# A four-layer graph network on one core: where the one-hot banks are built, and when a layer's first two parts are loaded

### What does this kernel compute?

```python
e = edge_attr @ enc_edge_w + enc_edge_b            # once
# each layer, z being the (normalised) node features:
msg = relu(z[src] + e) + 1e-7
m = msg * t
ex = exp(m - segment_max(m, dst)[dst])
alpha = ex / (segment_sum(ex, dst)[dst] + 1e-16)
agg = segment_sum(msg * alpha, dst)
out = mlp(z + agg)                                  # 64 -> 128 -> 64, layer norm between
h = h + out
```

### Which lines change?

In layer 0 only the first 17 banks (chunks 4 to 36) are built and used; the chunks 38 to 48 gather all of their columns there. Layer 1 loads these 17 banks and builds, uses and stores the last six. Layers 2 and 3 load all 23, as before. The load of a layer's first bank (both parts) is issued on ScalarE's queue after chunk 0's messages and exponents and chunk 1's penalties instead of before chunk 0.

```diff
+EARLY = 17
...
+def one_hot_bank(layer, c):
+    n = CHOSEN.index(c) if c in CHOSEN else None
+    return None if layer == 0 and n is not None and n >= EARLY else n
+
+
+def built_in(layer, n):
+    return layer == (0 if n < EARLY else 1)
...
+def gathered_tiles(layer, c):
+    return tiles(c) if one_hot_bank(layer, c) is None else BANK // P
...
+                if n >= EARLY:
+                    sp.wait_ge(z_split, 2)
...
-                    if layer == 0:
+                    if layer == 1 and c == 0:
+                        for n in range(EARLY, min(EARLY + 2, NB1H)):
+                            load_bits(n)
+                    if layer < 2:
                         for part in range(len(PARTS)):
-                            n = one_hot_bank(c + 2 + (part == 0))
-                            if n is not None:
+                            n = one_hot_bank(layer, c + 2 + (part == 0))
+                            if n is not None and built_in(layer, n):
                                 store_part(n, part)
...
-                if layer > 0:
-                    pe.wait_ge(hot_landed[part], 16 * ((layer - 1) * NB1H + n + 1))
+                if not built_in(layer, n):
+                    pe.wait_ge(hot_landed[part], 16 * (loads_before(layer, n) + 1))
                 for i in range(*PARTS[part]):
-                    if layer == 0:
+                    if built_in(layer, n):
                         pe.wait_ge(built, n * PIECES_1H + i + 1)
...
             for layer in range(LAYERS):
-                if layer > 0:
-                    for part in range(len(PARTS)):
-                        load_part(layer, 0, part)
                 for c in range(NCH):
...
                     if layer > 0:
                         for part in range(len(PARTS)):
-                            n = one_hot_bank(c + 2 - part)
-                            if n is not None and n + 1 < NB1H:
+                            n = -1 if c == 0 else one_hot_bank(layer, c + 2 - part)
+                            if n is not None and n + 1 < NB1H and not built_in(layer, n + 1):
                                 load_part(layer, n + 1, part)
...
                     softmax_sums(layer, c)
+                    n = one_hot_bank(layer, c + 3)
+                    if n is not None and built_in(layer, n):
+                        build_masks(n)
+                        build_part(layer, n, 0)
+                    n = one_hot_bank(layer, c + 2)
+                    if n is not None and built_in(layer, n):
+                        build_part(layer, n, 1)
                     if layer == 0:
-                        if one_hot_bank(c + 3) is not None:
-                            build_masks(one_hot_bank(c + 3))
-                            build_part(one_hot_bank(c + 3), 0)
-                        if one_hot_bank(c + 2) is not None:
-                            build_part(one_hot_bank(c + 2), 1)
```

More of the change, by code:

```diff
@@ L68, in first_tile, with banks_before, loads_before @@
     return SKIP if c == 0 else 0
[L71 to L76, removed]
+def one_hot_bank(layer, c):
[3 more added lines that the diff above has]
+    return layer == (0 if n < EARLY else 1)
+def banks_before(layer, n):
+    return n if layer == 0 else EARLY + (layer - 1) * NB1H + n
+def loads_before(layer, n):
+    return n if layer == 1 else EARLY + (layer - 2) * NB1H + n
+def gathered_tiles(layer, c):
+    return tiles(c) if one_hot_bank(layer, c) is None else BANK // P
 def part_of(i):
@@ L84, in keep_chunks @@
     return range(b * KEEP_CHUNKS, min((b + 1) * KEEP_CHUNKS, NCH))
-GATHERS_BEFORE = [[0] for _ in range(SLOTS)]
-for _c in range(NCH):
-    GATHERS_BEFORE[_c % SLOTS].append(GATHERS_BEFORE[_c % SLOTS][-1] + HALVES * (gathered_tiles(_c) - first_tile(_c)))
+GATHERS_UP_TO = []
+for _g in range(LAYERS * NCH):
+    _c = _g % NCH
+    GATHERS_UP_TO.append((GATHERS_UP_TO[_g - SLOTS] if _g >= SLOTS else 0) + HALVES * (gathered_tiles(_g // NCH, _c) - first_tile(_c)))
 assert NCH % SLOTS == 0 and NT % GB == 0 and SUB * P == NB1H * BANK_COLS
@@ L368, in _ @@
                         loaded += 1
-                    if layer == 0:
+                    if layer == 1 and c == 0:
+                        for n in range(EARLY, min(EARLY + 2, NB1H)):
+                            load_bits(n)
+                    if layer < 2:
                         for part in range(len(PARTS)):
-                            n = one_hot_bank(c + 2 + (part == 0))
-                            if n is not None:
+                            n = one_hot_bank(layer, c + 2 + (part == 0))
+                            if n is not None and built_in(layer, n):
                                 store_part(n, part)
-                        n = one_hot_bank(c + 2)
-                        if n is not None and n + 2 < NB1H:
+                        n = one_hot_bank(layer, c + 2)
+                        if n is not None and built_in(layer, n) and n + 2 < (EARLY if layer == 0 else NB1H):
                             load_bits(n + 2)
@@ L436, in _ @@
                     settle()
-                    for n in range(first_tile(c) * HALVES, gathered_tiles(c) * HALVES):
+                    for n in range(first_tile(c) * HALVES, gathered_tiles(layer, c) * HALVES):
                         col = c * KT * HALVES + n
@@ L485, in add_by_one_hot @@
                 x = X[(layer * NCH + c) % XS]
-                n = one_hot_bank(c)
+                n = one_hot_bank(layer, c)
                 if part == 0 and n == 0:
                     pe.wait_ge(z_split, layer + 1)
-                if layer > 0:
-                    pe.wait_ge(hot_landed[part], 16 * ((layer - 1) * NB1H + n + 1))
+                if not built_in(layer, n):
+                    pe.wait_ge(hot_landed[part], 16 * (loads_before(layer, n) + 1))
                 for i in range(*PARTS[part]):
-                    if layer == 0:
+                    if built_in(layer, n):
                         pe.wait_ge(built, n * PIECES_1H + i + 1)
@@ L504, in add_rows @@
                 s = g % SLOTS
-                pe.wait_ge(gathered[s], 16 * (layer * GATHERS_BEFORE[s][-1] + GATHERS_BEFORE[s][c // SLOTS + 1]))
-                for k in range(gathered_tiles(c)):
+                pe.wait_ge(gathered[s], 16 * GATHERS_UP_TO[g])
+                for k in range(gathered_tiles(layer, c)):
                     last = nc.tensor.matmul(X[g % XS][:, k * P:(k + 1) * P], gath[s][:, k * P:(k + 1) * P], ident[:, :],
@@ L543, in _ @@
                     add_rows(layer, c)
-                    if one_hot_bank(c + 1) is not None:
+                    if one_hot_bank(layer, c + 1) is not None:
                         add_by_one_hot(layer, c + 1, 1)
@@ L547, in _ @@
                         edge_product(layer, c + 2)
-                    if one_hot_bank(c + 2) is not None:
+                    if one_hot_bank(layer, c + 2) is not None:
                         add_by_one_hot(layer, c + 2, 0)
@@ L611, in load_part @@
                 a, b = PARTS[part]
-                act.wait_ge(used, (layer * NB1H + n - 1) * PIECES_1H + b)
-                if layer == 1:
-                    act.wait_ge(hot_stored[part], 16 * NB1H)
+                act.wait_ge(used, (banks_before(layer, n) - 1) * PIECES_1H + b)
+                if layer <= 2:
+                    act.wait_ge(hot_stored[part], 16 * (EARLY if layer == 1 else NB1H))
                 act.dma_start(one_hot[:, a:b].bitcast(f32), one_hot_dram[n * P:(n + 1) * P, a:b].bitcast(f32)).then_inc(hot_landed[part], 16)
@@ L877, in build_masks, with build_part @@
                                        bit_words[:, :].unsqueeze(2).broadcast_to([P, GB, BW]), ALU.bitwise_and))
-            def build_part(n, part):
+            def build_part(layer, n, part):
                 a, b = PARTS[part]
                 if n > 0:
-                    dve.wait_ge(used, (n - 1) * PIECES_1H + b)
+                    dve.wait_ge(used, (banks_before(layer, n) - 1) * PIECES_1H + b)
                     dve.wait_ge(hot_stored[part], 16 * n)
@@ L1030, in _ @@
                     softmax_sums(layer, c)
-                    if layer == 0:
-                        if one_hot_bank(c + 3) is not None:
-                            build_masks(one_hot_bank(c + 3))
-                            build_part(one_hot_bank(c + 3), 0)
-                        if one_hot_bank(c + 2) is not None:
-                            build_part(one_hot_bank(c + 2), 1)
+                    n = one_hot_bank(layer, c + 3)
+                    if n is not None and built_in(layer, n):
+                        build_masks(n)
+                        build_part(layer, n, 0)
+                    n = one_hot_bank(layer, c + 2)
+                    if n is not None and built_in(layer, n):
+                        build_part(layer, n, 1)
+                    if layer == 0:
                         if c in PREP_CHUNKS:
```

### What does the profiler show before the change?

One profiled execution on the slowest core, in us unless ns is written; L12 is line 12 of the kernel. 1 busy time (PEld: TensorE's weight loads), 2 busy tenths in 40 slices (PEclk: granted clock), 3 DMA queues, 4 the chain that ended last, 5 costly groups with the idle time before them and its releaser, 6 DMA issues. The chain is left out here.

```text
span 3688.4 us, 43542 instructions
## 1 busy us (share of the span) xinstructions
PE 2460.4 (67%) x16532; PEld 1283.0 (35%) x16532; DVE 2926.5 (79%) x2624; ACT 1523.9 (41%) x1675; POOL 2534.3 (69%) x2621
## 2 busy tenths in 40 slices
PE   3676776777327777777444778778732787787843
PEld 2333333333213333333232434334321343443423
DVE  6999999999647778887756778778864687887876
ACT  2333333444324444444423444444432444444442
POOL 5777776777257777777547777777744777777752
PEclk6888878898558989998657888889955889998975
DMA  5788888888337889999625888988843788898961
GB/s 155 228 256 241 247 237 218 244 257 232 78 96 211 257 244 256 251 257 256 157 82 133 246 250 248 251 251 245 233 88 88 213 245 245 249 260 246 254 155 36
DMA packets 1038194, 774.17 MB, mean 210 GB/s; under 512 B 912794, under 2 KB 931743, under 8 KB 1014368
## 3 DMA queue, kind: packets, MB, share of 16 engines
q1 hardware_dynamic: 933296, 446.69, 48.1%
q10 hardware_dynamic: 19872, 226.11, 16.9%
q0 software_dynamic: 84816, 98.59, 11.1%
HBM read 478.68 MB, written 292.44 MB: 209 GB/s over the span
## 5 line engine op out<-in xcount | busy, mean ns | idle before, releaser
L439 POOL DMA_INDIRECT gath<-z_table,idx x2488 | 2411.8, 969 | 927.4 <-issue 771.8
L497 PE MATMUL X<-one_hot,z_parts 128*64 128x512 fp8e5 x13800 | 1694.4, 409 | 214.3 <-DVE one_hot L885 214.3
L497 PEld LDWEIGHTS X<-one_hot,z_parts 128*64 128x64 bf16 x13800 | 813.2, 118 | 1106.4 <-issue 274.3
L507 PE MATMUL X<-ident,gath 128*128 128x128 f32 x1248 | 242.4, 349 | 758.2 <-DMA gath<-z_table,idx 758.2
L603 ACT ACTIVATE decay<-X 128x1024 f32<-128x1024 f32 (+1 forms) x204 | 207.2, 1016 | 1114.7 <-DVE X L793 1106.6
L591 ACT ACTIVATE msg<-X,edge_bias 128x1024 f32<-128x1024 f32 (+1 forms) x204 | 225.1, 1103 | 794.7 <-PE X L507 794.7
L774 DVE STREAM_TRANSPOSE rows_all<-state_all 128x1024 f32<-128x1024 f32 (+1 forms) x408 | 501.8, 1230 | 7.1
L507 PEld LDWEIGHTS X<-ident,gath 128*128 128x128 f32 x1248 | 193.9, 181 | 868.3 <-DMA gath<-z_table,idx 811.5
L803 DVE TENSOR_TENSOR_SCAN state_all<-decay,state_all,X 128x1024 f32<-128x1024 f32 (+1 forms) x204 | 466.3, 2286 | 28.9 <-ACT X L608 28.9
L788 DVE TENSOR_TENSOR_SCAN decay<-X,decay 128x1023 f32<-128x1023 f32 (+1 forms) x204 | 474.6, 2327 | 7.3
L786 DVE TENSOR_TENSOR decay<-decay,top 128x1 f32<-128x1 f32 x204 | 32.2, 158 | 563.2 <-ACT X L593 537.8
(11 more groups left out here) (146 smaller groups left out, 1030.2 us busy)
## 6 DMA issues: line engine op xcount, KB each, us to landing
rows_table<-rows_all SPq DMA_DIRECT2D x804, 256.0 KB
one_hot<-one_hot_dram ACTq DMA_DIRECT2D x69, 1920.0 KB
attr<-attr_t SPq DMA_DIRECT2D x200, 512.0 KB
one_hot<-one_hot_dram ACTq DMA_DIRECT2D x69, 1280.0 KB, 7.8
one_hot_dram<-one_hot SPq DMA_DIRECT2D x23, 1920.0 KB, 10.7
gath<-z_table,idx POOLq DMA_INDIRECT x2488
one_hot_dram<-one_hot SPq DMA_DIRECT2D x23, 1280.0 KB
keep<-keep_dram SPq DMA_DIRECT2D x200, 128.0 KB
```

The costliest lines, as they stand in the source:

```text
L439: pool.indirect_dma_start(out=gath[s][:, n * F:(n + 1) * F], out_offset=None, in_=z_table, in_offset=bass.IndirectOffsetOnAxis(ap=idx[:, c ...
L497: last = nc.tensor.matmul(x[h * F:(h + 1) * F, BANK:CH], z_parts[:, i * GB + k, third, :], one_hot[:, i, k, h * BANK:(h + 1) * BANK], star ...
L507: last = nc.tensor.matmul(X[g % XS][:, k * P:(k + 1) * P], gath[s][:, k * P:(k + 1) * P], ident[:, :], is_transpose=True, start=False, sto ...
```

### What were the times without the change?

| what | value |
|---|---|
| time, median of 3 | 3695.68 us |
| the profiled execution, its time and its span | 3690.26 us, 3688.4 us |
| busy share of the span: PE, PEld, DVE, ACT, POOL | 67%, 35%, 79%, 41%, 69% |
| mean granted TensorE clock of the span | 0.806 |
| gathers (L439), number, mean, all | x2488, 969 ns, 2411.8 us |
| one-hot matmuls (L497), number, mean, all | x13800, 409 ns, 1694.4 us |
| scans L788, L803, L819, mean of one | 2327, 2286, 2284 ns |
| transposes L774; L793; L806, mean of one | 1230; 1216; 1218 ns |
| `one_hot` loads on ACTq | x69 of 1920 KB, x69 of 1280 KB |
| `one_hot_dram` stores on SPq | x23 of 1920 KB, x23 of 1280 KB |

### Did it help?

About level: a run takes 0.46% more time than it did.

The kernel took 3712.73 us, the median of 8 runs (3710.67 to 3714.59), against 3695.64 us (3693.49 to 3698.0, 8 runs) for the kernel before on the same chip: +17.1 us, a ratio of 1.0046 with a 95% interval of 1.0035 to 1.0057. The profiled execution took 3710.65 us, its span is 3708.8 us.

The account below looks back on a forecast made before the run. VectorE and GpSimd were taken as nearly level late in layer 0, GpSimd alone as full in layer 1. Layer 0 +17, layer 1 +19 and layer starts -27 gave +9 us, 3705 us, range 3683 to 3727 us.

Parts of the forecast that it names:

- Layer 0, forecast +17 us: Late in layer 0: 48 more gathers, last gather some 39 us later, 21 us taken up by slack, leaving +17 us.
- Layer 1, forecast +19 us: Last 16 chunks of layer 1: 58 us of building added, VectorE's idle time takes the larger part, leaving +19 us.
- Layer starts, forecast -27 us: Between layers: with the 3.2 MB load behind chunk 0's messages, gathers wait about 9 us less, three times, -27 us.
- The rival: In layer 1: builds vanish wholly in VectorE's idle time, -10 us, 3686 us; faster by over 0.2% had chance 0.22.

### Why was the prediction right?

The main cause of the measured +17.1 us is that the six moved banks cost time in both layers that they touch, more than the moved load gives back. In layer 0 (+24.6 us) VectorE lost the work of building them, but GpSimd, almost as full before (174 of 180 us against VectorE's 178), got 48 more gathers at 1.25 us each. In layer 1 (+20.0 us) VectorE's idle time took up only a part of the building. With the banks moved alone the kernel took 40.6 us more than before; with the first bank's load moved alone it took 21.6 us less; together these make +19.0. With the 48 gathers left out of the kernel after, layer 0 ended 59.4 us earlier. The forecast was 3705 us, +9 us, slower; it was made of three terms, of which only the first was off by more than 1 us (it was 7.6 us too small), and it left out 3.7 us of layers 2 and 3.

- **Layer 0, forecast +17 us, measured +24.6.** The argument was that GpSimd's last gather comes 39 us later and that 21 us of this are absorbed. The first half held: the last gather ended at 988.49 - 33.06 = 955.4 us, before at 963.88 - 47.90 = 916.0, so 39.4 us later. The second half is the term that was mis-sized. The reserve was taken as 47.9 us minus the 27.0 that layer 1 needs from its last gather to its first agg gather, but layer 0 did not get down to layer 1's 27: it needed 33.1 (31.7 to 33.2 in the three other kernels with six banks moved), so the reserve was 14.8 us. One moved bank was enough to use it up: with one bank moved this stretch fell from 49.3 to 34.2 us. (39 - 21 is also 18, not the 17 that the forecast took.) The rows of the end of layer 0, after, show where more than half of the missing 6.1 us lies:

```profile
978.89 0.71 DVE L791 STREAM_TRANSPOSE rows_all<-state_all 128x512 f32<-128x512 f32 x1
...
979.63 4.05 SPq L400 DMA_DIRECT2D rows_table<-rows_all  x4
...
983.73 1.06 SPq L404 DMA_DIRECT2D rows_table<-ends_row  x1
988.49 0.94 POOL L474 DMA_INDIRECT agg<-rows_table,pos_i  x1 [33.06 <-DMA rows_table<-rows_all]
```

VectorE's last transpose ends at 979.60 us and the agg gathers begin 8.9 us later; in the kernel before these 8.8 us were there too (955.06 to 963.88), where layer 1 took 5.4 (1837.71 to 1843.08). Layer 0 stores full rows for its half chunk, 4.05 us of issue for four stores where layer 1 took 2.22, and its last stores land later; no run changed these stores. The other 2.5 us lie between the last gather and VectorE's last operation (24.2 us against 21.6 in layer 1 before). This was to be seen in the trace of before, by comparing the tails of layers 0 and 1 from VectorE's last operation on.

- **Layer 1, forecast +19 us, measured +20.0.** The mechanism was right: the building first fills VectorE's idle time, and what is left lengthens the layer. The forecast gave no working for how much the idle time takes up, so its text does not tell whether 19 was more than a lucky estimate. The trace of before would have given it: from 1617 us to the first agg gather (1843 us), where the building was to go, VectorE waits 39.3 us in all, and 58 - 39 is 19.

```profile
DVE decay L786 <- ACT X L593: 39.3, 14, 6.3
```

The same waits (in all, their number, the longest) in the kernel after (1633 to 1878 us) and with the building left out of it (1633 to 1861 us):

```profile
DVE decay L803 <- ACT X L613: 2.4, 1, 2.4
```

```profile
DVE decay L803 <- ACT X L613: 38.5, 14, 5.5
```

In these stretches VectorE was busy 234.9 us and 181.8 us. Of the 53.1 us of added work 36.1 fell into former waits, and the other 17 are what the building cost: the layer took 824.4 us with it and 807.2 without. The remaining 2.8 of the 20.0 us come with the moved load. The forecast did not see that the building stretches GpSimd's gathers here as well; it had counted that for layer 0 only, at 2.4 us a bank. The last gather of layer 1 ended 777.4 us after the first before (1816.09 - 1038.66) and 792.7 after (1846.67 - 1053.95), and the gathers' busy time rose by as much, from 588.2 to 603.4 us for the same 622 gathers. With the building left out it fell to 590.9: 12.5 us of the stretch are the building's, 2.1 us a bank, and the other 2.7 come from the layer's start (next but one point). But VectorE was full from 1633 us on, so its work ran beside the stretched gathers and these 12.5 us do not come on top of its 17; what the stretch would cost by itself no run shows. The time from the last gather to the first agg gather grew too, from 27.0 to 31.7 us, and was 27.0 again without the building.

- **Layer starts, forecast -27 us, measured -27.8.** The last z store landed in 2.4 us instead of 11.3 and the waits for it fell by about 9 us three times. The Trainium skill, "DMA: Bandwidth & Descriptors", section "Queues, rings and completion order", says that each DMA engine takes turns, packet by packet, between the queues that have work for it. The trace agrees in so far as the queues share the engines: a store of 64 KB issued 0.3 us after a 3.2 MB load on another queue landed after 11.3 us, and without the load in at most 2.4. How the turns were taken no run here shows.

- **Left out, +1.6 and +2.1 us in layers 2 and 3, and some 3 us of layer 1's growth.** The gathers now start while VectorE still splits z into its parts. Timeline after, layer 2:

```profile
1944.52 0.94 POOL L459 DMA_INDIRECT gath<-z_table,idx  x1 [0.30 <-issue]
1944.57 1.82 DVE L861 TENSOR_TENSOR shared<-shared,z_parts 128x1600 f32<-128x1600 f32 x1
1945.77 1.45 POOL L459 DMA_INDIRECT gath<-z_table,idx  x1 [0.30 <-issue]
1946.43 1.82 DVE L862 CAST z_parts<-shared 128x1600 bf16<-128x1600 f32 x1
1947.52 0.94 POOL L459 DMA_INDIRECT gath<-z_table,idx  x1 [0.30 <-issue]
1948.28 1.82 DVE L863 TENSOR_TENSOR z_parts<-shared,z_parts 128x1600 bf16<-128x1600 f32 x1
1948.76 2.16 POOL L459 DMA_INDIRECT gath<-z_table,idx  x1 [0.30 <-issue]
1951.23 0.94 POOL L459 DMA_INDIRECT gath<-z_table,idx  x1 [0.30 <-issue]
```

The gathers that began during the subtractions (the TENSOR_TENSOR lines) took 1.45 and 2.16 us; before, the splitting was over when they began. In layer 2 the gathers' busy time rose from 588.1 to 590.2 us.

The rival, that layer 1's builds vanish in VectorE's idle time (3686 us in all), falls with the measured +20 us of that layer.

### What carries over to other kernels?

Before work is moved off the engine that is full, count the next one with its issue gaps: late in layer 0 GpSimd was 75% busy, but with these gaps it was taken for 174 of 180 us, and the reserve ran out after about one bank of six (with one bank moved, layer 0 ended 9 us earlier; with six, 24.6 us later than before). Size a reserve by the stage's own tail (here the time from its last gather to its first agg gather), not by that of a like stage. Where work moves into another engine's idle time, add up that engine's waits in the very chunks where it will run: they are what is free. And look at what is issued just ahead of a small transfer that everybody waits for: a bulk load, sent 80 us before its first use, held that transfer back by 9 us in each of three layers, and moving it alone gave 21.6 us.

### What did the runs show of the hardware?

VectorE slows GpSimd's issue of indirect DMAs with some of its operations only, and by an amount that the rows give. From 1560 to 1840 us of the kernel after there are 214 gathers. The 42 that began while VectorE ran one of the operations that build a bank (the compare that makes the mask, and the ANDs of two SBUF tiles) took 1.24 us on the mean and up to 1.86, 12.5 us more in all than 42 undisturbed ones, as much as vanished when the building was left out. The 172 others took at most 0.95 us, beside VectorE's scans, transposes, subtractions and multiplications of full chunks, which have at most one of their two tiles in SBUF, the other in PSUM.

Each of the 42 was held until the one VectorE operation that was running at its start had ended, and no longer: it took 0.94 us plus what was left of that operation, less 0.12 us. Three ANDs in a row began at 1650.10, 1651.50 and 1652.90 us and took 1.48 us each; a gather that began at 1650.55, with 1.04 us of the first left, took 0.94 + 1.04 - 0.12 = 1.86 us, and the next, begun at 1652.71 with 0.27 us of the second left, took 1.10. At layer 2's start the subtractions of two SBUF tiles did the same: with 0.62 us of one left a gather took 1.45 us, with 1.34 us of the other 2.16, while a gather begun during the cast of z took 0.94, and so did one begun 0.05 us before the first subtraction.

The Trainium skill, "SBUF — State Buffer", section "Who interferes with whom", says that a VectorE instruction with two inputs in SBUF contends with a GpSimd instruction that reads SBUF, since its second input comes through an interface that they share. The trace agrees for the ANDs and subtractions of two SBUF tiles; the compare, which has one tile and one column, held gathers in the same way. Which part of a gather waits no run here shows.
